# A recommender's interaction layer on one core: two embedding tables held on the chip by columns and picked from there, in place of one looked up by one-hot products

## The chip, the cores and the metric

The kernel runs on one core of a Trainium2 chip. The metric is device time in microseconds (us) of one execution; the same program is executed several times and the median is taken. Smaller is better.

## What is computed

For each of 2048 samples: a small MLP of 13 dense features gives a vector of 128, 26 tables of 6250 x 128 give one row each, and the 27 vectors are multiplied with each other pair by pair. The MLP's vector and the 351 products go through one projection to 512 outputs. All of it is in fp32; indices over 6249 are clamped to the last row.

```python
h = relu(dense @ W0 + b0); h = relu(h @ W1 + b1)     # 13 -> 512 -> 256
b_mlp_out = h @ W2 + b2                              # 256 -> 128
emb = vmap(lambda tbl, idx: tbl[idx])(emb_tables, emb_indices)   # (26, 2048, 128)
T = concatenate([b_mlp_out[:, None, :], transpose(emb, (1, 0, 2))], axis=1)
Z = einsum('bnd,bmd->bnm', T, T)
Z_flat = Z[:, row, col]                              # 351 pairs above the diagonal
return concatenate([b_mlp_out, Z_flat], axis=1) @ Wp + bp
```

## The kernel before, in words

The five engines have hand-written programs that meet at semaphores; nothing is planned by a tool, so the order in each `@block` is the order of execution. The batch is cut into 16 tiles of 128 samples. A loop over 8 steps holds two tiles ("slots" s = 0 and 1), each with buffers of its own.

**Lookup.** GpSimd gathers tables 0 to 24, one indirect DMA per table and tile (L256): 128 rows of 512 bytes into `rows[s]`, samples on partitions. It may begin a tile when TensorE has transposed the tile two before it (`transposed`). Table 23 (`BY_ROW`) of slot 1 is fetched by SP instead, one DMA per sample (L237), 32 at a time, after SP has loaded 32 row addresses into registers (L232); SP starts a step's 128 when VectorE has signalled `near_free` (L547). Table 25 lies in SBUF (`hot_table`, rows on partitions, in 50 cuts of 125). VectorE compares the indices of two tiles with the row numbers (L510, a 125x256 one-hot matrix per cut) and TensorE multiplies cut by cut (L282, 50 products of two passes each, into `hot_ps`), spread in between its other work; ScalarE copies the result (L434).

**A tile.** The tables are taken in 7 groups of up to 4. For each group TensorE waits for `gathered`, transposes the rows into one of two PSUM banks (L325), and VectorE (even groups, L543) or ScalarE (odd, L425) copies them to `vecT[s]`, which has 27 columns per sample: the MLP's vector and 26 rows. In slot 0 the MLP of both tiles runs between the groups (L297 to L304 on TensorE, L406 to L412 on ScalarE). Then TensorE forms the 27x27 products of each sample (L337, the "grams"), VectorE transposes them (L559), ScalarE packs the pairs (L442, L446), TensorE turns them (L350), VectorE copies them (L562), TensorE projects (L342, L355), and ScalarE copies the outputs (L453) and stores them (L455).

**The start.** The indices come in three pieces and are clamped and turned into row numbers on VectorE (L474 to L481); SP issues the pieces of `hot_table` (L217, ten transfers) and the projection's weights (L224, 43 transfers).

Of the kernel before, what the change touches and what calls it, by code (L numbers as in the profile page):

```python
# [19 lines left out]
def recommender_kernel(nc, dense, indices, w0, b0, w1, b1, w2, b2, tables, wp, bp, out):  # L20
    fp32 = mybir.dt.float32
    i32 = mybir.dt.int32
    u8 = mybir.dt.uint8
    ALU = mybir.AluOpType
# [26 lines left out]
    PICKED = TABLES - 1  # L51
    BY_ROW = PICKED - 2
    PIECES = [(0, 2), (2, 13), (13, PICKED)]
    CUT = 125
    CUTS = VOCAB // CUT
    SET = 5
    SETS = CUTS // SET
    RING = 2
    AHEAD = 5
    BESIDE = 3  # L60
    assert CUT * CUTS == VOCAB and SET * SETS == CUTS and SETS % RING == 0
    CUT_LOADS = 5
    LOADED = CUTS // CUT_LOADS
    EVEN = CUT // 16 * 16
# [8 lines left out]
    def group_tables(k):  # L73
        return range(k * GROUP, min(PICKED, (k + 1) * GROUP))

# [4 lines left out]
    with ctx:  # L80
# [13 lines left out]
        raw_idx = sb("raw_idx", [P, PICKED, TILES], i32)  # L94
        clamped = sb("clamped", [P, PICKED, TILES])
        table_i = sb("table_i", [P, PICKED], i32)
        table = sb("table", [P, PICKED])
        table_plus = sb("table_plus", [P, PICKED, TILES])
        row_idx = sb("row_idx", [P, PICKED, TILES], i32)
        limits = sb("limits", [P, 4])  # L100
        near_clamped = sb("near_clamped", [1, STEPS, P])
        near_wrapped = sb("near_wrapped", [1, STEPS, P])
        near_start = sb("near_start", [1, STEPS, P], i32)
        cut_i = sb("cut_i", [P, CUTS], i32)
        cut_row = sb("cut_row", [P, CUTS])
        hot_raw = sb("hot_raw", [P, BATCH], i32)
        hot_row = sb("hot_row", [P, STEPS + 1, SLOTS, P])
        hot_table = sb("hot_table", [CUT, CUTS, D])
        hot = sb("hot", [P, RING * SET, SLOTS * P])
        near_raw = hot[0:1, 0:BATCH // (SLOTS * P), :].rearrange("a r c -> a (r c)").bitcast(i32)  # L110
# [12 lines left out]
        rows = [sb(f"rows{s}", [P, PICKED, D]) for s in range(SLOTS)]  # L123
        vecT = [sb(f"vecT{s}", [P, P, N]) for s in range(SLOTS)]
        prod = sb("prod", [P, N + HALF, Q])
# [10 lines left out]
        hot_ps = ps("hot_ps", [P, 512])  # L136
        dense_ps = [mlp_ps, hot_ps]
# [16 lines left out]
        limits_ready = sem("limits_ready")  # L154
        cut_i_ready = sem("cut_i_ready")
# [105 lines left out]
        @block.tensor  # L261
        def _(pe):
            pe.wait_ge(ident_ready, 1)

            pe.wait_ge(dense_loaded, 16)

            for t in range(TILES):
# [323 lines left out]
```

## Time and profile before

| | |
|---|---|
| median of 3 runs | 513.0 us (512.6 to 514.66) |
| the profiled execution | 512.45 us, its span 510.6 us |
| TensorE matmul busy | 439.0 us, 86% of the span |
| GpSimd busy | 374.0 us, 73% |
| VectorE, ScalarE busy | 234.7 us (46%), 123.2 us (24%) |
| moved by DMA | 36.83 MB, mean 72 GB/s |
| mean granted TensorE clock | 0.977 of full speed |

The span runs from the first instruction to the last. An engine's busy time counts its own operations, not its waits, and not register, branch and DMA-issuing instructions; those stand in the trace under the queue's name (ACTq, DVEq, SPq). PE is TensorE, PEld its weight loads, ACT ScalarE, DVE VectorE, POOL GpSimd, SP the engine that only issues DMAs. The profile names an idle engine's releaser; "issue" means that it waited for nothing shown. A fp32 matmul in the program shows as two.

### The profile page before, as it was taken

To read this page: it belongs to the slowest core of one execution; us is meant where nothing else is said; L and a number is where in the kernel's file an instruction comes from. 1 tells how busy PE (TensorE), PEld (TensorE's weight loads), DVE (VectorE), ACT (ScalarE), POOL (GpSimd) and SP (SyncE) were. 2 spreads that over 40 slices of the span, in tenths; PEclk is the share of its full clock that TensorE was granted. 3 is DMA by queue.
4 is the path that set the end of the run, shared out by engine and by line. 5 is a ranking of instruction groups with operands and counts; after the bars stand their busy time and mean duration, and the time that the engine had idled before them with its cause. 6 is when DMAs were issued, how large, how long until landed. Compare 5 with 4: busy or idle time off the path is not lost.

```text
span 510.6 us, 16008 instructions
## 1 busy us (share of the span) xinstructions
PE 439.0 (86%) x5778; PEld 327.1 (64%) x5778; DVE 234.7 (46%) x587; ACT 123.2 (24%) x230; POOL 374.0 (73%) x400
## 2 busy tenths in 40 slices
PE   4579793798989999998989896998789987799966
PEld 2467672477766767686757775686566856567644
DVE  6976252353444526353545343453525525354234
ACT  3002230123322313223312331223213222123221
POOL 6777777777777777777777777777777777777760
PEclk9799997999999999999999999999989999999989
DMA  9984333343434343433334343333433334343330
GB/s 209 247 160 63 53 78 53 56 75 54 75 52 74 54 64 65 73 53 54 73 54 74 54 75 52 75 54 52 74 57 72 54 53 73 54 74 54 74 52 21
DMA packets 23325, 36.83 MB, mean 72 GB/s; under 512 B 11824, under 2 KB 13744, under 8 KB 23183
## 3 DMA queue, kind: packets, MB, share of 16 engines
q0 software_dynamic: 12544, 25.72, 33.7%
q1 hardware_dynamic: 5492, 4.84, 4.2%
q10 hardware_dynamic: 5276, 6.13, 3.8%
q8 instruction: 6, 0.10, 0.1%
q14 instruction: 7, 0.06, 0.0%
HBM read 32.45 MB, written 4.19 MB: 72 GB/s over the span
## 4 chain that ended last, share of the span: by engine, by line
POOL 73%; issue 23%; PE 2%; DMA 1%; POOLq 0%; ACT 0%; DVE 0%; DVEq 0%
POOL rows L256 73%; DMA rows<-in_L_rec_emb_tables_dram,row_idx 1%; PE out_ps L355 1%; PE gram_ps L337 0%; DMA raw_idx<-in_r_emb_indices_dram 0%; PE hot_ps L282 0%; POOLq L80 0%; PE out_ps L342 0%; PE trans_ps L325 0%; ACT out_sb L453 0%; ACT vecT L425 0%; PE pair_ps L350 0%; PE gram_ps L350 0%; DVE row_idx L481 0%; DVE table_plus L477 0%
## 5 line engine op out<-in xcount | busy, mean ns | idle before, releaser
L256 POOL DMA_INDIRECT rows<-in_L_rec_emb_tables_dram,row_idx x392 | 373.1, 952 | 121.3 <-issue 119.2
L282 PE MATMUL hot_ps<-hot,hot_table 125*128 125x256 f32 x850 | 216.6, 394 | 9.1 <-DVE hot L510 9.0
L282 PEld LDWEIGHTS hot_ps<-hot,hot_table 125*128 125x128 f32 x850 | 158.0, 196 | 49.0 <-issue 27.1
L510 DVE TENSOR_SCALAR hot<-hot_row,cut_row 125x256 f32 (+1 forms) x435 | 134.3, 374 | 28.0 <-PE hot_ps L282 27.1
L543 DVE COPY vecT<-trans_ps 128x512 f32<-128x512 f32 (+1 forms) x56 | 59.5, 1062 | 132.8 <-PE trans_ps L325 132.8
L425 ACT ACTIVATE vecT<-trans_ps 128x512 f32<-128x512 f32 (+1 forms) x56 | 60.5, 1079 | 127.5 <-PE trans_ps L325 127.5
L325 PE MATMUL trans_ps<-ident,rows 128*128 128x128 f32 x400 | 64.2, 278 | 23.1 <-DMA rows<-in_L_rec_emb_tables_dram,row_idx 15.4
L337 PE MATMUL gram_ps<-vecT 128*27 128x27 f32 x4096 | 59.5, 194 | 24.0 <-ACT vecT L412 7.6
L325 PEld LDWEIGHTS trans_ps<-ident,rows 128*128 128x128 f32 x400 | 50.2, 142 | 37.8 <-issue 18.4
L337 PEld LDWEIGHTS gram_ps<-vecT 128*27 128x27 f32 x4096 | 48.4, 104 | 38.8 <-issue 21.5
L559 DVE STREAM_TRANSPOSE prod<-gram_ps 128x864 f32<-128x864 f32 x16 | 17.3, 1083 | 74.3 <-PE gram_ps L337 74.3
L355 PE MATMUL out_ps<-wp_pair,pairT 117*128 117x512 f32 (+1 forms) x96 | 46.4, 600 | 0.0
L442 ACT ACTIVATE pairs<-prod 128x117 f32<-128x117 f32 x48 | 17.7, 399 | 97.2 <-DVE prod L559 96.7
L300 PE MATMUL mlp_ps<-h,w_sb 128*128 128x256 f32 x128 | 30.3, 379 | 0.0
L406 ACT ACTIVATE h<-mlp_ps 128x256 f32<-128x256 f32 x32 | 12.8, 401 | 68.6 <-PE mlp_ps L297 62.1
L300 PEld LDWEIGHTS mlp_ps<-h,w_sb 128*128 128x128 f32 x128 | 23.1, 190 | 2.5
L355 PEld LDWEIGHTS out_ps<-wp_pair,pairT 117*128 117x128 f32 (+1 forms) x96 | 15.6, 189 | 12.1 <-DVE pairT L562 5.6
L297 PE MATMUL mlp_ps<-features,w_sb 14*128 14x256 f32 x64 | 22.2, 426 | 1.1 <-DMA b_sb<-in_L_rec_b_dram 1.1
L453 ACT ACTIVATE out_sb<-out_ps 128x512 f32<-128x512 f32 x16 | 9.6, 597 | 47.5 <-PE out_ps L355 47.5
L342 PE MATMUL out_ps<-wp_mlp,vecT 128*128 128x512 f32 x32 | 19.0, 674 | 0.3 <-issue 0.3
L562 DVE COPY pairT<-gram_ps 117x128 f32<-117x128 f32 x32 | 9.3, 292 | 17.6 <-PE gram_ps L350 17.6
L297 PEld LDWEIGHTS mlp_ps<-features,w_sb 14*128 14x128 f32 x64 | 9.4, 182 | 10.8 <-issue 10.8
(46 smaller groups left out, 113.4 us busy)
## 6 DMA issues: line engine op xcount, KB each, us to landing
rows<-in_L_rec_emb_tables_dram SPq DMA_DIRECT2D x1024, 0.5 KB
rows<-in_L_rec_emb_tables_dram,row_idx POOLq DMA_INDIRECT x392, 2.5
out_dram<-out_sb ACTq DMA_DIRECT2D x16, 256.0 KB, 3.1
hot_table<-in_L_rec_emb_tables_dram SPq DMA_DIRECT2D x5, 560.0 KB
hot_raw<-in_r_emb_indices_dram ACTq DMA_DIRECT2D x1, 1024.0 KB, 9.0
w_sb<-in_L_rec_W_dram ACTq DMA_DIRECT2D x1, 512.0 KB
wp_pair<-in_L_rec_Wp_dram SPq DMA_DIRECT2D x14, 26.0 KB
hot_table<-in_L_rec_emb_tables_dram SPq DMA_DIRECT2D x5, 65.0 KB
```

The source lines that it names most:

```text
L256: pool.indirect_dma_start(out=rows[s][:, n, :], out_offset=None, in_=table_rows, in_offset=bass.IndirectOffsetOnAxis(ap=row_idx[:, n, t:t ...
L282: mm = pe.matmul(hot_ps[:, 0:SLOTS * P], hot_table[:, c, :], hot[0:CUT, c % (RING * SET), :], start=(c == 0), stop=(c == CUTS - 1))
L297: mm = pe.matmul(dst, w0_sb[:, c * P:(c + 1) * P], features[:, :], start=True, stop=True)
L300: mm = pe.matmul(dst, w1_sb[:, k, (c - K0) * P:(c - K0 + 1) * P], h0[:, k, :], start=(k == 0), stop=(k == K0 - 1))
L325: mm = pe.transpose(trans_ps[g % 2][:, n % GROUP, :], rows[s][:, n, :], ident[:, :])
L337: mm = pe.matmul(gram_ps[Q * j:Q * j + N, g // 16, (g % 16) * N:(g % 16 + 1) * N], v, v, start=True, stop=True)
L342: pe.matmul(out_ps[:, :], vecT[s][:, :, 0], wp_mlp[:, :], start=True, stop=False)
L355: return pe.matmul(out_ps[:, :], pairT[0:k, c, :], wp_pair[0:k, c, :], start=False, stop=(c == CHUNKS - 1))
L425: act.activation(vecT[s][:, :, 1 + GROUP * k:1 + GROUP * k + m].rearrange("d b n -> d n b"), trans_ps[1][:, 0:m, :], ACT.Copy).then_inc(co ...
L442: act.activation(pairs[:, c, :].rearrange("p (r k) -> p r k", k=HALF), src, ACT.Copy)\
L510: made = dve.tensor_scalar(hot[0:CUT, (q % RING) * SET + k, :], hot_row[0:CUT, bass.ds(i, 1), :, :].rearrange("q i s p -> q (i s p)"), cut ...
L543: dve.tensor_copy(vecT[s][:, :, 1 + GROUP * k:1 + GROUP * k + m].rearrange("d b n -> d n b"), trans_ps[0][:, 0:m, :]).then_inc(copied_dve, 1)
```

## The change

Tables 24 and 25 are both held in SBUF, turned: `columns[h]` has 128 partitions (the vector's elements) and 6250 columns (the rows), 25 KB a partition each. In place of a product, the vector of a sample is copied as one column into `vecT`: ScalarE does so for table 24, VectorE for table 25, 128 copies each per tile. The source address comes from a register.

- **Indices.** For tables 22, 24 and 25 VectorE also makes an index local to the table; TensorE transposes it (as products with the identity), ScalarE copies it to one partition: for tables 24 and 25 as 16-bit numbers, so that a 32-bit word holds two. An engine loads 16 words into registers for 32 copies (`load_picks`) and takes each half by a remainder and a shift.
- **The columns.** SP loads table 25 to a stage buffer in five pieces, and each piece of table 24 when TensorE has transposed those of table 25 that lie there. TensorE transposes four cuts of 125 rows into one of four PSUM banks; VectorE copies 7 of the 26 banks' fillings, ScalarE 19. TensorE, ScalarE and VectorE begin with tile 0 behind that.
- **A tile's picks** come in four chunks of 32. VectorE does its first chunk half before it waits for the grams of the tile before, half after its pair copies, and the others behind groups (0, 2, 4) in slot 0 and (0, 1, 3) in slot 1; ScalarE its first ahead of packing the tile before, its second around the output copy, the others behind groups (1, 3) and (0, 2). VectorE's are `tensor_copy`, ScalarE's `activation` with Copy. Tiles 0 and 1 stand in front of the loop, which now runs over steps 1 to 7.
- **Gathers.** GpSimd gathers tables 0 to 23; SP fetches table 22 for slot 1 from step 1 on, GpSimd in step 0. The last table (23) is a group by itself, the seventh; 20 to 22 are the sixth.
- The one-hot products, VectorE's compares and what prepared them are gone.

```diff
-    PICKED = TABLES - 1
-    BY_ROW = PICKED - 2
+    BY_ACT, BY_DVE = TABLES - 2, TABLES - 1
+    GATHERED = TABLES - 2
+    BY_ROW = GATHERED - 2
...
+    PER_WORD = 2
+    CHUNK = 32
+    PICKS = P // CHUNK
+    STEPS_ACT = ((1, 3), (0, 2))
+    STEPS_DVE = ((0, 2, 4), (0, 1, 3))
...
+            for k in range(CUT_LOADS):
+                load(0, k)
+            for k in range(CUT_LOADS):
+                sp.wait_ge(stage_turned, min(TURNS, -(-(k + 1) * LOADED // GROUP)))
+                load(1, k)
...
-                for n in [n for k in range(GROUPS) for n in pool_tables(s, k)]:
+                for n in [n for k in range(GROUPS) for n in (group_tables(k) if t < SLOTS else pool_tables(s, k))]:
...
+            for h in range(len(HELD)):
+                for c in range(CUTS):
...
+                    mm = pe.transpose(turn_banks[g % TURN_BANKS][:, place * CUT:(place + 1) * CUT], stage[:, c, :],
+                                      ident[0:CUT, 0:CUT])
...
-                            if k < SETS - AHEAD:
-                                hot_rows(i, (AHEAD + k) * SET, (AHEAD + k + 1) * SET)
-                        else:
-
-                            hot_rows(i + 1, BESIDE * (k + 1), min(BESIDE * (k + 2), AHEAD * SET - 2))
...
-                    pe.wait_ge(hot_copied, SLOTS * (i + 1))
+                    pe.wait_ge(picked_act, SLOTS * i + s + 1)
+                    pe.wait_ge(picked_dve, SLOTS * i + s + 1)
...
+            def pick(s, first, picks):
+                for p, column in enumerate(picks):
+                    made = act.activation(vecT[s][:, first + p, 1 + BY_ACT:2 + BY_ACT],
+                                          columns[HELD.index(BY_ACT)][:, bass.ds(column, 1)], ACT.Copy)
+                return made
...
+                    if k in STEPS_ACT[s]:
+                        made = pick(s, chunk * CHUNK, load_picks(i, s, chunk))
+                        chunk += 1
...
+                after = (i, 1) if s == 0 else (i + 1, 0)
+                pick(after[1], 0, load_picks(*after, 0))
+                act.wait_ge(turned, SLOTS * i + s + 2)
...
+                picks = load_picks(*after, 1)
+                pick(after[1], CHUNK, picks[0:CHUNK // 2])
+                act.wait_ge(projected, SLOTS * i + s + 1)
...
+                pick(after[1], CHUNK + CHUNK // 2, picks[CHUNK // 2:CHUNK])
...
+            def load_picks(i, s, chunk):
+                words = slice(chunk * CHUNK // PER_WORD, (chunk + 1) * CHUNK // PER_WORD)
...
+                return [within(pick) for word in pairs_of for pick in (word % (1 << 16), word >> 16)]
+
+            def pick(s, first, picks):
+                for p, column in enumerate(picks):
+                    made = dve.tensor_copy(vecT[s][:, first + p, 1 + BY_DVE:2 + BY_DVE],
+                                           columns[HELD.index(BY_DVE)][:, bass.ds(column, 1)])
+                return made
...
+                    if k in STEPS_DVE[s] and not first:
+                        made = pick(s, chunk * CHUNK, load_picks(i, s, chunk))
...
+                picks = load_picks(*after, 0)
+                pick(after[1], 0, picks[0:CHUNK // 2])
+                dve.wait_ge(gram_done, SLOTS * i + s + 1)
...
+                pick(after[1], CHUNK // 2, picks[CHUNK // 2:CHUNK])
...
-                        if s == 0 and k <= 2:
-                            hot_set(i, AHEAD + RING + k)
```

## Rows read from the trace of the kernel before

**Rows 1.** The page's part 4: the chain that ended last, by engine and line.
```profile
POOL 73%; issue 23%; PE 2%; DMA 1%; POOLq 0%; ACT 0%; DVE 0%; DVEq 0%
```

**Rows 2.** Lines and timeline of GpSimd: busy us, mean ns, idle before; start, length.
```profile
L256 POOL DMA_INDIRECT rows<-in_L_rec_emb_tables_dram,row_idx x392 | 373.1, 952 | 121.3 <-issue 119.2 <-DVE row_idx L481 2.1
...
3.57 1.11 POOL L256 DMA_INDIRECT rows<-in_L_rec_emb_tables_dram,row_idx  x1 [2.08 <-DVE row_idx L481]
...
494.97 0.94 POOL L256 DMA_INDIRECT rows<-in_L_rec_emb_tables_dram,row_idx  x1 [0.30 <-issue]
```

**Rows 3.** Windows and lines, two tiles near mid-span: PE, PEld, DVE, ACT, POOL busy.
```profile
192.20:254.40 62.20, 58.52 (x752) 44.43 (x750) 30.82 (x77) 17.48 (x32) 47.16 (x50) 1.00 0.38 62
...
L282 PE MATMUL hot_ps<-hot,hot_table 125*128 125x256 f32 x123 | 30.8, 384 | 0.5 <-DVE hot L510 0.5
```

**Rows 4.** The page's part 5: the one-hot products and compares.
```profile
L282 PE MATMUL hot_ps<-hot,hot_table 125*128 125x256 f32 x850 | 216.6, 394 | 9.1 <-DVE hot L510 9.0
...
L510 DVE TENSOR_SCALAR hot<-hot_row,cut_row 125x256 f32 (+1 forms) x435 | 134.3, 374 | 28.0 <-PE hot_ps L282 27.1
```

**Rows 5.** Instructions of lines L237 and L232 (ns min/median/max), then two transfers in the timeline.
```profile
L237 SPq MOVE rows<-in_L_rec_emb_tables_dram x1024: 29/29/42, 36.5 to 487.1; - x171
L237 SPq DMA_DIRECT2D rows<-in_L_rec_emb_tables_dram x1024: 218/225/338, 36.6 to 487.1; - x171
...
L232 SPq TENSOR_LOAD <-near_start x32: 2031/2040/2544, 34.5 to 475.0; - x32
...
182.15 0.54 SPq L237 DMA_DIRECT2D rows<-in_L_rec_emb_tables_dram  x2
```

**Rows 6.** VectorE's first memsets in the timeline; register instructions of L541, L510, L455.
```profile
1.17 0.12 DVE L465 MEMSET limits<- 128x1 f32 x3 [1.17 <-PEq L578]
...
L541 DVEq ALU_OP  x48: 40/40/40, 41.7 to 489.7; - x48
...
L510 DVEq FUSED_REGOPS  x16: 57/60/71, 38.8 to 461.7; - x16
...
L455 ACTq FUSED_REGOPS  x16: 37/37/37, 69.7 to 508.0; - x16
```

**Rows 7.** ScalarE's copies: lines by form, line L434, and two of those in the timeline.
```profile
L425 ACT ACTIVATE vecT<-trans_ps 128x512 f32<-128x512 f32 x48 | 57.1, 1189 | 95.7 <-PE trans_ps L325 95.7
...
L425 ACT ACTIVATE vecT<-trans_ps 128x128 f32<-128x128 f32 x8 | 3.4, 423 | 31.7 <-PE trans_ps L325 31.7
...
L434 ACT ACTIVATE vecT<-hot_ps x16: 477/488/494, 56.4 to 469.9; 128x128 f32<-128x128 f32 x16
...
233.09 0.74 ACT L434 ACTIVATE vecT<-hot_ps 128x128 f32<-128x128 f32 x2
```

**Rows 8.** VectorE: lines by form, then the last tile's stage behind the grams.
```profile
L543 DVE COPY vecT<-trans_ps 128x512 f32<-128x512 f32 x48 | 56.2, 1170 | 124.2 <-PE trans_ps L325 124.2
...
501.96 1.08 DVE L559 STREAM_TRANSPOSE prod<-gram_ps 128x864 f32<-128x864 f32 x1 [1.56 <-PE gram_ps L337]
503.94 0.29 DVE L562 COPY pairT<-pair_ps 117x128 f32<-117x128 f32 x1 [0.89 <-PE pair_ps L350]
504.61 0.29 DVE L562 COPY pairT<-gram_ps 117x128 f32<-117x128 f32 x1 [0.38 <-PE gram_ps L350]
505.63 0.29 DVE L562 COPY pairT<-gram_ps 117x128 f32<-117x128 f32 x1 [0.72 <-PE gram_ps L350]
```

**Rows 9.** The start: a window (last figure GB/s) and the first grams.
```profile
2.40:29.40 27.00, 14.61 (x62) 10.92 (x63) 23.76 (x46) 3.94 (x6) 20.05 (x20) 0.87 1.06 245
...
57.70 2.45 PE L337 MATMUL gram_ps<-vecT 128*27 128x27 f32 x149 [0.95 <-ACT vecT L412]
```

**Rows 10.** The end, timeline: the last tile's grams.
```profile
499.58 2.33 PE L337 MATMUL gram_ps<-vecT 128*27 128x27 f32 x256 [0.61 <-ACT vecT L425]
```

**Rows 11.** Timeline at 22 us: the longest gather and the VectorE operation beside it.
```profile
22.11 1.73 POOL L256 DMA_INDIRECT rows<-in_L_rec_emb_tables_dram,row_idx  x1 [0.30 <-issue]
...
21.86 1.15 DVE L522 TENSOR_SCALAR hot_row<-hot_raw,limits 128x1024 f32<-128x1024 int32 x1
```

More of the change, by code:

```diff
@@ L204, in recommender_kernel, with within, turned_by_dve, copied_by @@
         assert sum(load[3] for load in WP_LOADS) == CHUNKS * PAIRS
+        def within(pick):
+            return nc.s_assert_within(
+                pick, 0, VOCAB - 1,
+                skip_runtime_bounds_check_because="clamped to the table's rows by VectorE")
+        def turned_by_dve(g):
+            return g < TURNS and g % 2 == 0
+        def copied_by(g):
+            if turned_by_dve(g):
+                return columns_dve, g // 2 + 1
+            return columns_act, (g + 1) // 2 if g < TURNS else g + 1 - DVE_TURNS
         block = ctx.enter_context(nc.Block())
@@ L389, in _, with copy_dense @@
                 act.sem_inc(stored[s], 16)
-            act.wait_ge(ones_ready, 1)
-            for h in range(TILES // 4):
+            def copy_dense(h):
                 act.wait_ge(denseT_done, h + 1)
@@ new lines, in load_picks @@
+            def load_picks(i, s, chunk):
+                words = slice(chunk * CHUNK // PER_WORD, (chunk + 1) * CHUNK // PER_WORD)
+                _, pairs_of = nc.values_load_multi_w_load_instructions(
+                    column_idx[HELD.index(BY_ACT)][:, bass.ds(i, 1), s, words].rearrange("a b w -> a (b w)"),
+                    engines=[mybir.EngineType.Activation], min_val=0, max_val=(VOCAB - 1) * ((1 << 16) + 1),
+                    skip_runtime_bounds_check_because="two indices, each clamped to the table's rows by VectorE")
+                return [within(pick) for word in pairs_of for pick in (word % (1 << 16), word >> 16)]
@@ new lines, in _, with load_picks @@
+            dve.wait_ge(columns_dve, DVE_TURNS)
+            dve.wait_ge(columns_act, ACT_FIRST)
+            dve.wait_ge(idx_copied, 10)
+            dve.wait_ge(idx_padded, 2)
+            def load_picks(i, s, chunk):
+                words = slice(chunk * CHUNK // PER_WORD, (chunk + 1) * CHUNK // PER_WORD)
+                _, pairs_of = nc.values_load_multi_w_load_instructions(
+                    column_idx[HELD.index(BY_DVE)][:, bass.ds(i, 1), s, words].rearrange("a b w -> a (b w)"),
+                    engines=[mybir.EngineType.DVE], min_val=0, max_val=(VOCAB - 1) * ((1 << 16) + 1),
+                    skip_runtime_bounds_check_because="two indices, each clamped to the table's rows by VectorE")
+                return [within(pick) for word in pairs_of for pick in (word % (1 << 16), word >> 16)]
@@ L567 @@
+            for chunk in range(PICKS):
+                made = pick(0, chunk * CHUNK, load_picks(0, 0, chunk))
+            made.then_inc(picked_dve, 1)
+            tile(0, 0, True)
+            tile(0, 1, False)
+            with dve.Fori(1, STEPS) as i:
+                for s in range(SLOTS):
+                    tile(i, s, False)
 _INS = ['r_dense', 'r_emb_indices', 'L0_rec_W0', 'L0_rec_b0', 'L0_rec_W1', 'L0_rec_b1', 'L0_rec_W2',
```

401 lines of the change are left out of this document (205 added, 196 removed).

## The prediction, made before the changed kernel was built or run

> **What bounds the kernel now.** I read the chain that ended last first: 73% of it is GpSimd's gathers and 23% is "issue" [rows 1]. The lines view says what that is: 392 gathers, 373.1 us busy, and 119.2 us of gaps of 0.30 us in front of them, with no other engine as releaser except 2.1 us before the first [rows 2]. So GpSimd never waits after its start at 3.57 us: it issues a gather every (373.1 + 119.2) / 392 = 1.256 us until 495.9 us, and 14.7 us later the span ends [rows 2]. TensorE looks busy (58.5 of 62.2 us in a pair of tiles), but 30.8 us of that are the one-hot products of table 25 [rows 3], and GpSimd never waits for it.
>
> **What the change removes.** Table 24 leaves GpSimd's list and table 22 takes the place of 23 on SP's queue, where tiles 0 and 1 are now gathered by GpSimd: 24 x 16 - 7 = 377 gathers for 392. At 1.256 us that is 473.5 for 492.3 us, 18.8 us less. TensorE loses 850 matmuls (216.6 us) and VectorE 435 compares (134.3 us) [rows 4]: off the chain, so nothing by themselves. SP issues 896 row transfers for 1024; a step's 128 took about 50 us (0.32 us each and four register loads of 2.04 us) [rows 5], against some 59 us for two tiles afterwards, so SP stays behind cover, with about 5 us to spare after the rows have landed.
>
> **What it adds per tile.** 128 one-column copies on ScalarE (table 24) and 128 on VectorE (table 25), each with its address worked out in registers, and on both engines four register loads of 16 words. No row has any of these, so each is bounded.
> - A register load of 32 words takes SP 2.03 to 2.54 us [rows 5]. For 16 words: half of it (1.0) if it goes by word, all of it (2.0) if not. I take 1.3, nearer to the per-word end, because 32 words in 2.04 us is more than a fixed latency would need.
> - A copy on VectorE. Its place in the queue is at least 0.03 us: three one-column memsets took 0.12 us together, so at most 0.04 us from start to start, and I take 0.03. Its address needs low or high half, times four, plus base: I expect one fused register instruction, like the 57 to 71 ns ones in front of the compares, plus about 0.03 us until the next instruction starts, which is what SP shows between instructions (0.54 us for two transfers of 0.225 and one move of 0.029) [rows 5, 6]. 0.03 + 0.06 + 0.03 = 0.12; I take 0.125. Low end 0.10 (a 40 ns step), high end 0.24 (three steps of 40 ns, each with its 0.03, and the place in the queue).
> - A copy on ScalarE. Its fused step is 37 ns [rows 6], so 0.03 + 0.05 + 0.03 = 0.105 with a longer one. But the engine itself may need more: the strided copies of 512 and 128 columns took 1.189 and 0.423 us, a line that leaves 0.17 us at no columns. Two copies of 0.49 us in 0.74 us (starts 0.25 us apart) show that neighbours overlap [rows 7], so I take 0.105 and keep 0.17 as the high end.
> The Trainium skill (ScalarE: Activation LUTs, What ACT_TABLE_LOAD costs) has an ACTIVATE with immediates at 186 ns plus 0.833 ns an element and neighbours overlapping by about 93 ns. By that, an estimate from that page, a column would hold the engine 0.09 us, and the register steps would stay the longer part; the starts 0.25 us apart at 128 strided elements speak for overlap too.
>
> **A tile on VectorE.** 128 x 0.125 = 16.0; four loads 5.2; the stage behind the grams, which no pick can pass because it stands in order: transpose 1.08, then 0.89 + 0.29 + 0.38 + 0.29 + 0.72 + 0.29 = 2.86 with the three pair copies [rows 8]; the last small copy 0.4, as on ScalarE [rows 7]; about twelve register steps for waits at 0.07 = 0.9. The three large copies of 1.17 [rows 8] run while the sequencer loads registers, so at nothing; if that cover is gone they cost up to 3.5. The wait for the grams (2.33 us on TensorE [rows 10]) is covered by a load and 16 picks, 3.3. Sum 26.5, and I add 1.1 for waiting on ScalarE, which has 32 picks queued ahead of the packing that VectorE's pair copies need: 27.6.
> **A tile on ScalarE.** 128 x 0.105 = 13.4; loads 5.2; register steps 0.9; all its other operations 17.48 / 2 = 8.7 [rows 3], of which two large copies (2.4) lie beside register loads: 6.3. Sum 25.8. Without overlap (0.17) it is 34.1.
>
> **The start.** Now TensorE forms the first grams at 57.7 us [rows 9]. Afterwards GpSimd has tile 0 gathered by 3.6 + 24 x 1.256 = 33.7 and tile 1 by 63.9, but two tables of 3.2 MB come through one stage buffer. From 2.4 to 29.4 us the kernel moved 245 GB/s [rows 9]; 6.4 MB and the gathers beside it (128 rows of 512 bytes each 1.256 us, 52 GB/s) need 6.4 MB / 193 GB/s = 33 us, so the last piece lands near 36, and with its turns (ScalarE copies table 24's 13 banks at about 1.19 = 15.5 us, mostly while pieces arrive) ScalarE is free near 42. Tile 0 then needs from it four loads and 128 picks (18.6) and some 8 us of other copies [rows 3], one behind the other: its grams start near 70 us, 12 us later than now. GpSimd may begin tile 2 at 63.9 and tile 3 near 94 only once tiles 0 and 1 are transposed; I put 1 us of stall there (ends 0 and 6).
>
> **The sum has two lines, and the later one counts.** (a) GpSimd: 3.6 + 473.5 + 1 + 14.7 (TensorE's one-hot products leave the tail, but ScalarE's 32 picks enter ahead of the packing) = 492.8 us of span. (b) The engines that copy: grams of tile 0 at 70, fifteen more tiles of T, then 12.5 from the last grams to the end (11.0 now [rows 10], and 1.5 for ScalarE's picks): 82.5 + 15 T; T = 27.6 gives 496.5. They lie that close because the copying engines start a tile late and must catch up. The profiled execution was 512.45 us for a span of 510.6, and the median of the runs is 513.0, so 2.4 us go on top: 495 by (a), 499 by (b). I forecast 498. By (b) the change only breaks even at T = 28.5 us, though GpSimd's tile would be 29.6: a copying engine that merely keeps up with GpSimd (T = 29.6, 529 us) loses, because its late start is never caught up.
>
> **Rivals.**
> 1. VectorE's tile is the bound (slower). With a pick of 0.145 and a load of 1.6: 18.6 + 6.4 + 6.3 = 31.3, 82.5 + 15 x 31.3 + 2.4 = 554; with 0.135 and 1.5 it is 529. It decides from T = 28.5, a pick of 0.132. For it: the half-word needs one more operation than any address in the kernel before. Against: the fused steps are short. 0.32.
> 2. Even: T between 28.3 and 28.7, about 513. What GpSimd saves is eaten by the late start. 0.08.
> 3. ScalarE's copies don't overlap (0.17): T near 34, 82.5 + 15 x 34.1 + 2.4 = 596 us; the row with starts 0.25 us apart speaks against it. 0.05.
> 4. VectorE's plain copies hold up GpSimd. One gather took 1.73 us for 0.94 while a VectorE operation of 1.15 us read and wrote SBUF in parallel [rows 11]; the 435 compares did not (392 gathers, mean 952 ns) [rows 2]. If every column copy cost GpSimd its 0.06 us, a tile would take 29.6 + 7.7 and the kernel some 610 us. 0.05.
> The Trainium skill bears on rival 4: its page SBUF — State Buffer (Who interferes with whom) says that a VectorE copy in a two-port mode locks GpSimd out of the shared port pair, descriptor writing included, and VectorE: DVE Perf Modes (What auto-detection actually checks) wants an outermost dimension that is even or equal; one column has none, so I read it as one-port.
> 5. The change does less than it says (an address that the engine works out in three register instructions, pick 0.24 on VectorE): the same mechanism as rival 1 at its far end, T near 42 and over 700 us. 0.02, within neither range.
>
> **How the numbers follow.** Forecast 0.48 (T below 28.3, 495 to 510); rivals 0.32, 0.08, 0.05, 0.05, 0.02. A measurement of this kernel can tell about 0.5% from no change. Faster by over 0.5%: 0.48 plus 0.03 of rival 2, 0.51. Within 0.5%: 0.07 (0.05 of rival 2, 0.02 of rival 1). Slower: 0.42. The range reaches from line (a) without its stall and with 2 us less of tail, 492, to 558 of rival 1 at its slow side, and leaves out rivals 3 to 5 and what rival 1 has above. The forecast's own range is 493 to 510.
>
> **What would show it.** Right: 377 gathers in the same 1.256 us, a chain still by GpSimd, "issue" as its only releaser after tile 3, register instructions of some 60 to 75 ns and one-column copies 0.12 to 0.13 us apart on VectorE, register loads of 1.0 to 1.5 us, grams of tile 0 near 70 us and of the last near 484. Wrong: a GpSimd that waits for TensorE's transposes tile after tile (rival 1 or 3, told apart by which copying engine is never idle), or gathers whose mean is well above 952 ns (rival 4).

## The result, and the profile after

The changed kernel is slower by a quarter.

| | before | after |
|---|---|---|
| median (6 runs each, same chip) | 512.96 us (512.46 to 514.66) | 651.81 us (644.42 to 656.1) |
| ratio of the faster executions | | 1.264 [1.26, 1.268] |
| the profiled execution, its span | 512.45, 510.6 us | 656.1, 654.3 us |
| TensorE, GpSimd busy | 86%, 73% | 56%, 55% |
| VectorE, ScalarE busy | 46%, 24% | 64%, 67% |
| mean granted TensorE clock | 0.977 | 0.691 |

Two of the changed kernel's six executions (656.1, which is the traced one, and 655.75 us) lie over 1.5% above its fastest and are left out of the ratio, which leaves it a median of 648.5 us; from here on every kernel is taken in this way, and differences are against 648.5.

No engine is busy for more than two thirds of the span any more. The page of the changed kernel (its chain; groups as line, operation, count, busy us, mean ns, idle before and its releaser):

```profile
q14 instruction: 127, 1.04, 0.6%
...
PE 32%; DVE 20%; issue 19%; ACT 16%; DVEq 5%; ACTq 4%; DMA 3%; SPq 0%
...
L289 POOL DMA_INDIRECT rows<-in_L_rec_emb_tables_dram,row_idx x377 | 356.1, 945 | 234.8 <-PE trans_ps L373 120.3
L610 DVE COPY vecT<-columns 128x1 f32 x2080 | 319.6, 154 | 70.0 <-issue 49.0
L489 ACT ACTIVATE vecT<-columns 128x1 f32 x2112 | 296.9, 203 | 40.2 <-issue 27.5
L373 PE MATMUL trans_ps<-ident,rows 128*128 128x128 f32 x384 | 90.1, 378 | 96.0 <-DVE vecT L622 60.7
...
L348 PE MATMUL mlp_ps<-features,w_sb 14*128 14x256 f32 x64 | 34.5, 634 | 73.9 <-ACT h L470 72.2
...
L524 ACT ACTIVATE pairs<-prod 128x117 f32<-128x117 f32 x48 | 17.5, 395 | 60.9 <-DVE prod L638 60.4
```

GpSimd's gathers, 73% of the chain of before [rows 1], are gone from it. They are not slower, 945 ns for 952 [rows 2]; but GpSimd now stands for 120.3 us until TensorE has transposed a tile, and TensorE stands behind the copies of VectorE (L622) and of ScalarE (L470, the MLP's h). The column copies (L610, L489) are the two largest groups of the engines that copy. A record may overlap the next one, so their pitch is read from the timeline, and the register work from the instructions of each line (ns min/median/max; L602 and L481 are the register loads):

```profile
L610 DVEq FUSED_REGOPS  x2080: 90/95/111, 29.1 to 651.1; - x190
...
L489 ACTq FUSED_REGOPS  x2112: 72/76/94, 47.6 to 653.6; - x192
...
L602 DVEq TENSOR_LOAD <-column_idx x65: 1095/1101/1581, 27.7 to 641.0; - x65
...
L481 ACTq TENSOR_LOAD <-column_idx x66: 1007/1022/1209, 46.4 to 646.9; - x66
```

An address step is one fused instruction, as forecast, but of 95 and 76 ns, where the fused steps of before took 57 to 71 and 37 [rows 6]. The loads are somewhat cheaper than the 1.3 us taken. The first and the last grams, in TensorE's timeline, answer to [rows 9, 10]:

```profile
80.79 1.45 PE L386 MATMUL gram_ps<-vecT 128*27 128x27 f32 x75 [5.97 <-ACT vecT L489]
...
641.76 3.21 PE L386 MATMUL gram_ps<-vecT 128*27 128x27 f32 x256 [5.60 <-DVE vecT L622]
```

So a tile takes (641.8 - 80.8) / 15 = 37.4 us, not 27.6, and the grams of tile 0 start at 80.8, not 70. The forecast's own line (b) with these two gives 80.8 + 15 x 37.4 + 12.5 + 1.8 = 656, the time of the traced execution (12.5 from the last grams to the end of the span, as forecast; 1.8 from the span to the time). What is to be explained is a tile of 37.4 us. Two tiles after [rows 3], in the windows view (PE, PEld, DVE, ACT, POOL busy, then granted clock):

```profile
199.20:274.40 75.20, 41.08 (x613) 26.90 (x612) 50.08 (x271) 49.50 (x280) 44.03 (x47) 0.70 0.30 50
```

The two tiles of a step don't last alike. VectorE's timeline, from the stage behind slot 0's grams to that behind slot 1's:

```profile
237.65 1.08 DVE L638 STREAM_TRANSPOSE prod<-gram_ps 128x864 f32<-128x864 f32 x1 [2.78 <-PE gram_ps L386]
...
241.52 2.61 DVE L610 COPY vecT<-columns 128x1 f32 x16
245.86 3.44 DVE L610 COPY vecT<-columns 128x1 f32 x21 [1.73 <-issue]
249.66 1.80 DVE L610 COPY vecT<-columns 128x1 f32 x11 [0.36 <-issue]
251.42 1.16 DVE L622 COPY vecT<-trans_ps 128x512 f32<-128x512 f32 x1
252.81 5.25 DVE L610 COPY vecT<-columns 128x1 f32 x32 [0.23 <-issue]
258.02 1.16 DVE L622 COPY vecT<-trans_ps 128x512 f32<-128x512 f32 x1
...
266.51 2.62 DVE L610 COPY vecT<-columns 128x1 f32 x16 [0.63 <-issue]
270.88 1.08 DVE L638 STREAM_TRANSPOSE prod<-gram_ps 128x864 f32<-128x864 f32 x1 [1.75 <-PE gram_ps L386]
```

In slot 1 (33.2 us) VectorE waits for others for 1.75 us at the grams and, as forecast, 2.0 us at its three pair copies, and otherwise always has work, its register loads counted: 32 picks take 5.25 us, 0.165 each, and each large copy is followed 1.4 us after its start by picks, so it does hide a register load, as the sum assumed. ScalarE's timeline of slot 0 in the same step:

```profile
202.57 2.26 ACT L489 ACTIVATE vecT<-columns 128x1 f32 x16 [0.67 <-ACT out_sb L537]
208.14 0.38 ACT L470 ACTIVATE h<-mlp_ps 128x256 f32<-128x256 f32 x1 [3.31 <-issue]
209.83 0.39 ACT L470 ACTIVATE h<-mlp_ps 128x256 f32<-128x256 f32 x1 [1.30 <-PE mlp_ps L348]
210.87 1.18 ACT L503 ACTIVATE vecT<-trans_ps 128x512 f32<-128x512 f32 x1 [0.66 <-PE trans_ps L373]
212.17 4.47 ACT L489 ACTIVATE vecT<-columns 128x1 f32 x32
...
229.03 0.47 ACT L473 ACTIVATE h<-mlp_ps,b_sb 128x256 f32<-128x256 f32 x1 [3.40 <-PE mlp_ps L351]
...
238.77 0.40 ACT L524 ACTIVATE pairs<-prod 128x117 f32<-128x117 f32 x1 [2.30 <-DVE prod L638]
...
272.00 0.40 ACT L524 ACTIVATE pairs<-prod 128x117 f32<-128x117 f32 x1 [5.62 <-DVE prod L638]
```

Slot 0 holds all of the MLP's copies and, at 204.8 us, the loop's jump, behind which ScalarE stands for 3.31 us with nothing to wait for. By the starts of the grams, slot 1 takes 34.1 us in nearly every step, slot 0 40.3 to 44.0. In slot 1 ScalarE is early (5.62 us of waiting for `prod`). TensorE's wait in front of the grams says the same for all 16 tiles (line L386: who ended it, us, times):

```profile
  DVE vecT L622: 43.2, 8
  ACT vecT L476: 6.3, 7
  ACT vecT L489: 6.0, 1
```

VectorE ended it in the eight tiles of slot 1, ScalarE in the eight of slot 0.

### The profile page after: what moved, and what is told of

Its sections match the earlier page's. It is cut to its first block, busy times and chain, and to the rows that moved or that the text cites. A ratio compares the mean times of both kernels' runs of the same rounds, so it can differ in the third digit from the quotient of the medians.

```text
span 654.3 us, 22348 instructions
## 1 busy us (share of the span) xinstructions
PE 368.0 (56%) x5092; PEld 241.9 (37%) x5092; DVE 418.1 (64%) x2225; ACT 436.6 (67%) x2356; POOL 356.9 (55%) x384
## 4 chain that ended last, share of the span: by engine, by line
PE 32%; DVE 20%; issue 19%; ACT 16%; DVEq 5%; ACTq 4%; DMA 3%; SPq 0%
DVE vecT L610 16%; PE gram_ps L386 10%; ACT vecT L489 10%; PE out_ps L400 5%; DVEq L602 5%; PE mlp_ps L351 4%; PE trans_ps L373 3%; ACTq L481 3%; PE mlp_ps L348 3%; DVE prod L638 3%; DMA stage<-in_L_rec_emb_tables_dram 2%; PE mlp_ps L355 2%; ACT pairs L524 2%; PE gram_ps L395 1%; DVE vecT L622 1%
## 5 line engine op out<-in xcount | busy, mean ns | idle before, releaser
L289 POOL DMA_INDIRECT rows<-in_L_rec_emb_tables_dram,row_idx x377 | 356.1, 945 | 234.8 <-PE trans_ps L373 120.3
L610 DVE COPY vecT<-columns 128x1 f32 x2080 | 319.6, 154 | 70.0 <-issue 49.0
L489 ACT ACTIVATE vecT<-columns 128x1 f32 x2112 | 296.9, 203 | 40.2 <-issue 27.5
L373 PE MATMUL trans_ps<-ident,rows 128*128 128x128 f32 x384 | 90.1, 378 | 96.0 <-DVE vecT L622 60.7
L373 PEld LDWEIGHTS trans_ps<-ident,rows 128*128 128x128 f32 x384 | 62.5, 193 | 133.7 <-DVE vecT L622 67.6
L386 PE MATMUL gram_ps<-vecT 128*27 128x27 f32 x4096 | 70.4, 213 | 65.8 <-DVE vecT L622 43.2
L622 DVE COPY vecT<-trans_ps 128x512 f32<-128x512 f32 (+2 forms) x56 | 57.1, 1019 | 71.5 <-PE trans_ps L373 48.0
L386 PEld LDWEIGHTS gram_ps<-vecT 128*27 128x27 f32 x4096 | 59.2, 124 | 81.1 <-DVE vecT L622 55.1
L348 PE MATMUL mlp_ps<-features,w_sb 14*128 14x256 f32 x64 | 34.5, 634 | 73.9 <-ACT h L470 72.2
L503 ACT ACTIVATE vecT<-trans_ps 128x512 f32<-128x512 f32 (+2 forms) x56 | 57.6, 1029 | 18.6 <-PE trans_ps L373 18.6
L351 PE MATMUL mlp_ps<-h,w_sb 128*128 128x256 f32 x128 | 53.1, 588 | 21.6 <-ACT h L473 21.6
L524 ACT ACTIVATE pairs<-prod 128x117 f32<-128x117 f32 x48 | 17.5, 395 | 60.9 <-DVE prod L638 60.4
L351 PEld LDWEIGHTS mlp_ps<-h,w_sb 128*128 128x128 f32 x128 | 37.3, 305 | 31.2 <-ACT h L473 23.8
L638 DVE STREAM_TRANSPOSE prod<-gram_ps 128x864 f32<-128x864 f32 x16 | 17.3, 1083 | 39.3 <-PE gram_ps L386 37.4
L470 ACT ACTIVATE h<-mlp_ps 128x256 f32<-128x256 f32 x32 | 12.2, 380 | 37.7 <-PE mlp_ps L348 20.4
```

What stands on the lines that cost most here:

```text
L289: pool.indirect_dma_start(out=rows[s][:, n, :], out_offset=None, in_=table_rows, in_offset=bass.IndirectOffsetOnAxis(ap=row_idx[:, n, t:t ...
L348: mm = pe.matmul(dst, w0_sb[:, c * P:(c + 1) * P], features[:, :], start=True, stop=True)
L351: mm = pe.matmul(dst, w1_sb[:, k, (c - K0) * P:(c - K0 + 1) * P], h0[:, k, :], start=(k == 0), stop=(k == K0 - 1))
L373: mm = pe.transpose(trans_ps[g % 2][:, n - first_of(k), :], rows[s][:, n, :], ident[:, :])
L386: mm = pe.matmul(gram_ps[Q * j:Q * j + N, g // 16, (g % 16) * N:(g % 16 + 1) * N], v, v, start=True, stop=True)
L489: made = act.activation(vecT[s][:, first + p, 1 + BY_ACT:2 + BY_ACT], columns[HELD.index(BY_ACT)][:, bass.ds(column, 1)], ACT.Copy)
```

## The experiments

Theory A at the outset: a tile is a chain through both copying engines, each making the other wait. Rival B: VectorE's own work is the tile (the forecast's first rival). Rival C: GpSimd's gathers are held up. C falls at once: the gathers are 945 ns in the changed kernel and 944 to 946 in e1 to e4. The first four kernels are single executions beside one of the kernel before at 513.64 us; all others were timed on three further chips, where the kernel before had medians of 512.9 to 515.1. "Tile" is what a tile lasts in mid-run by the starts of the grams, "jump" the time from the loop's branch to the next instruction of that engine.

| run | us | ratio | tiles: slot 1, slot 0 | jump, VectorE / ScalarE |
|---|---|---|---|---|
| after | 648.5 | 1.264 [1.26, 1.268] | 34, 41 | 2.8 to 4.1 / 2.5 to 3.3 |
| e1_no_picks | 491.4 | | 28.6, 30 (GpSimd's pace) | 0.1 / 0.2 |
| e2_no_dve_picks | 609.5 | | 28, 42 | 0.1 / 2.7 to 3.2 |
| e3_no_act_picks | 601.7 | | 33.5, 36 | 3.4 to 3.7 / 0.2 |
| e4_fixed_addr | 516.1 | | 24, 35 | 0.06 / 0.08 |
| e5_act_late | 661.1 | 1.287 [1.282, 1.293] | 34, 42 | 2.8 to 4.0 / 2.5 to 3.5 |
| e6_half_picks | 499.3 | 0.972 [0.969, 0.974] | 25, 30 | 0.3 / 0.2 |
| e7_one_index_a_word | 616.3 | 1.197 [1.191, 1.203] | 31.5, 39.5 | 2.8 to 3.1 / 2.5 to 3.4 |
| e8_times_one | 653.7 | 1.275 [1.270, 1.280] | 34.5, 40 | 3.3 to 3.6 / 2.5 to 3.8 |
| e9_unrolled | 621.8 | 1.213 [1.210, 1.215] | 33, 37 | none |
| e10_unrolled_one_index | 587.6 | 1.146 [1.140, 1.151] | 30.4, 36 | none |
| e11_dummy_products | 662.8 | 1.293 [1.287, 1.298] | 34, 43 | 3.0 to 4.3 / 2.8 to 3.3 |
| e12_even_act | 630.8 | 1.228 [1.222, 1.235] | 34, 38 | 3.4 to 3.8 / 2.5 to 3.4 |
| e13_even_unrolled_one | 567.6 | 1.101 [1.096, 1.106] | 30.7, 33.7 | none |

**1. Whose picks? (e1 to e3)**

```diff
-                for p, column in enumerate(picks):
-                    made = dve.tensor_copy(vecT[s][:, first + p, 1 + BY_DVE:2 + BY_DVE],
-                                           columns[HELD.index(BY_DVE)][:, bass.ds(column, 1)])
-                return made
+                n = len(picks)
+                return dve.tensor_copy(vecT[s][:, first:first + n, 1 + BY_DVE], columns[HELD.index(BY_DVE)][:, 0:n])
```

(e2; e3 does the same on ScalarE, e1 on both; the register loads go with them.)

> Leaves out the lookup of tables 24 and 25: each chunk of one-column copies, on ScalarE and on VectorE, is one copy of 16 or 32 neighbouring columns at a fixed address, without register loads and address steps. The start (both tables loaded, turned and copied) stays. Theory A (the tile time of 37.4 us is a chain that runs through the picks of both engines): the tile falls to GpSimd's 29.6 us or below, GpSimd waits for nothing after tile 3, about 495 to 505 us. Rival B (VectorE's own work is the whole bound): the same here. Rival C (the gathers themselves have become slower beside the column copies): also about 500, with gathers shorter than in the changed kernel (mean below 945 ns).

> Leaves out the lookup of table 25 alone: VectorE's chunks become one wide copy each, ScalarE's 128 picks a tile stay. Theory A: the chain keeps ScalarE's part, the MLP's copies behind its picks above all, so the tile lands between, 31 to 34 us, and the kernel at 550 to 600 us. Rival B: with VectorE's 26 us of picks gone GpSimd paces, 495 to 515 us.

> Leaves out the lookup of table 24 alone: ScalarE's chunks become one wide copy each, VectorE's 128 picks a tile stay. Theory A: between, 32 to 35 us a tile, 560 to 610 us, and the two slots' tiles become alike, for the MLP's copies no longer wait behind picks. Rival B: VectorE's work is as before, so nothing changes, 635 to 655 us with slots still at 34 and 41 us.

Without picks GpSimd sets the pace and waits for nobody: 491.4 us, a little under line (a)'s 495. So the gathers' side of the forecast held, and the loss comes with the picks. Either engine's picks alone cost 110 us or more, and both 157. Rival B is refuted: without VectorE's picks 609.5 us were measured where it had 495 to 515. But plain A falls short too (it had 550 to 600 for e2): the two losses do not add. ScalarE's picks alone (e2) give a mean tile of 34.4 us, VectorE's alone (e3) 34.7, both together 37.4, and e2 shows where: its slot 1 falls to 28 us, its slot 0 stays at 42. The page of e2 and of e3, the chain that ended last:

```profile
PE 33%; ACT 31%; issue 19%; ACTq 8%; DMA 5%; DVE 3%; SPq 1%
```

```profile
DVE 41%; issue 21%; PE 19%; DVEq 11%; DMA 3%; ACT 3%; SPq 1%; ACTq 0%
```

**2. The copy or its address? (e4)**

```diff
+                return range(CHUNK)
...
-                                           columns[HELD.index(BY_DVE)][:, bass.ds(column, 1)])
+                                           columns[HELD.index(BY_DVE)][:, 97 * column:97 * column + 1])
```

> Leaves out the right choice of columns: all 256 one-column copies a tile stay, but at fixed addresses, without register loads and address steps. If the address steps are what makes a pick long (0.165 us on VectorE, 0.138 on ScalarE), copies come 0.03 to 0.08 us apart on VectorE and 0.09 to 0.11 on ScalarE, and the kernel takes 500 to 540 us; the difference to e1 is what the copies themselves cost. If the engines' own time of a small copy (0.154 and 0.203 us) were the limit, copies stay 0.14 to 0.20 us apart and the kernel above 600 us. Code per tile is halved too, so a stall at the loop's end of 2.5 to 4 us should shrink if it is code loading.

All 4192 copies are still there, in 516.1 us. The instructions of their two lines in e4 (ns min/median/max):

```profile
L612 DVE COPY vecT<-columns x2080: 132/143/189, 26.6 to 510.5; 128x1 f32<-128x1 f32 x190
...
L490 ACT ACTIVATE vecT<-columns x2112: 180/188/239, 45.1 to 513.6; 128x1 f32<-128x1 f32 x192
```

They overlap: from start to start 0.060 us on VectorE and 0.093 on ScalarE, for 0.165 and 0.1375 with an address from a register. Copying costs 516 - 491 = 25 us, the register work 648.5 - 516 = 132: loads, address steps, and, since the jump falls to 0.06 us with a body half as long, the jump.

**3. What does a second index in a word cost? (e7)**

```diff
-    PER_WORD = 2
+    PER_WORD = 1
...
-                return [within(pick) for word in pairs_of for pick in (word % (1 << 16), word >> 16)]
+                return [within(word) for word in pairs_of]
```

> Nothing is left out: each index has a 32-bit word of its own, an engine loads 32 words for 32 copies, and takes no remainder or shift. The load should go from 1.0 to 1.1 us to some 2.0 (SP's of 32 words takes 2.04). If the remainder and shift are what made the register step 95 ns on VectorE and 76 on ScalarE, the steps fall to about 60 and 40 ns, copies come 0.13 and 0.10 us apart, and a tile changes by 4 x 1.0 - 128 x 0.035 = -0.5 us on each engine: 635 to 655 us, no real gain. If the step keeps its length (one fused instruction whatever is in it), each tile has 4 us more on both engines: 690 to 720 us.

```profile
L610 DVEq FUSED_REGOPS  x2080: 46/46/46, 28.6 to 612.2; - x190
...
L489 ACTq FUSED_REGOPS  x2112: 5/37/43, 47.8 to 614.9; - x192
...
L602 DVEq TENSOR_LOAD <-column_idx x65: 2099/2103/2523, 26.2 to 602.8; - x65
```

Faster than the changed kernel by 32 us, and 19 under the nearer expectation. The remainder or shift makes the step 49 ns longer on VectorE, 39 on ScalarE; copies come 0.115 and 0.098 us apart. A load of 32 words takes 2.10 us on VectorE for 1.10 of 16: by the word. A tile saves 128 x 0.049 = 6.3 us on VectorE and pays 4.0, net 2.3, and 15 x 2.3 is 35 us. My expectation had the plain step at 60 ns, after [rows 6], and it is 46.

**4. The jump (e9, e10)**

```diff
-            with act.Fori(1, STEPS) as i:
+            for i in range(1, STEPS):
...
-            with dve.Fori(1, STEPS) as i:
+            for i in range(1, STEPS):
```

> Nothing is left out: on ScalarE and VectorE the loop over steps 1 to 7 is written out, so that neither jumps back. If the 2.5 to 4.1 us between the jump and the next instruction are a fetch of the loop's beginning, which straight code has ahead of time, both engines lose 3 us a step, the tiles of slot 0 fall from 41 to 36 to 38 us and the time to 620 to 635 us. If code that long is fetched too slowly whichever way it is written, the waits turn up in other places as issue time and the time stays 640 to 656 us, or rises.

> Nothing is left out: the written-out loops with one index a word. The single index took 35 us off (616). If the jumps' waits are worth 15 to 30 us and add up with it, 585 to 600 us; if the waits go elsewhere, 610 to 618. Either way more than the 513 of the kernel before, because a table's column then still costs VectorE 0.115 + 0.066 us and ScalarE 0.098 + 0.061 with its share of the load, 128 times a tile.

27 us, and 61 with one index a word, for 32 + 27: they add up. Not all of the 27 are the jumps'. VectorE's six stand for 22 us in the changed kernel; written out, it also has 168 register instructions fewer that worked on the loop's counter, 9.2 us in sum, and ScalarE 210, 9.6 us. ScalarE's timeline of e9, over the place where the jump was (3.31 us there in the changed kernel):

```profile
200.31 2.27 ACT L489 ACTIVATE vecT<-columns 128x1 f32 x16 [0.52 <-ACT out_sb L537]
202.48 0.36 ACT L470 ACTIVATE h<-mlp_ps 128x256 f32<-128x256 f32 x1
```

**5. The order of ScalarE's chunks (e5, e12, e13)**

```diff
-    STEPS_ACT = ((1, 3), (0, 2))
+    STEPS_ACT = ((5, 6), (0, 2))
```

> Nothing is left out: ScalarE's third and fourth chunk of slot 0 move from behind groups 1 and 3 to behind groups 5 and 6, so that its MLP copies no longer stand behind 64 picks. If a tile's time is a chain through the engines, TensorE waits less for h (now 72 us of waits at the hidden layer in the profile), the tiles of slot 0 fall from 41 to some 35 us, those of slot 1 stay at 34, and the time is 605 to 625 us. If instead each engine's own sum of work sets the tile, the order within it is worth nothing: 640 to 655 us.

A miss for both: 661 us, slower by 12. TensorE's waits in e5:

```profile
PE gram_ps L386 <- ACT vecT L489: 78.1, 7, 15.8
...
PE mlp_ps L348 <- ACT h L470: 40.7, 8, 6.2
```

The wait at the MLP fell from 72 to 41 us as meant, and 78 us of waiting for ScalarE's picks took its place at the grams. Slot 0 is as long as ScalarE's whole work there, whatever its order. So the theory became D: a tile lasts as long as the later engine needs in that slot; ScalarE in slot 0, VectorE in slot 1. The two kernels with one engine's picks bear it out: the later of 41.6 (e2) and 36.3 us (e3) in slot 0, and of 28.0 and 33.3 in slot 1, give a mean of 37.2 over the fifteen tiles, and 37.4 was measured with both. Then a chunk must leave slot 0 for the place where ScalarE waited 5.6 us:

```diff
-                chunk = 2
+                chunk = 2 if s == 1 or first else 3
...
-                    if k in STEPS_ACT[s]:
+                    if k in (STEPS_ACT[s] if s == 1 or first else STEPS_ACT[s][1:]):
...
                 pick(after[1], 0, load_picks(*after, 0))
+                if s == 1:
+                    pick(after[1], 2 * CHUNK, load_picks(*after, 2))
```

> Nothing is left out, and every chunk is still picked: ScalarE's third chunk for slot 0's tile moves from behind group 1 of that tile to the end of the tile before it, ahead of the packing, where ScalarE waits 5.6 to 6.1 us for prod. If a tile lasts as long as the later of the two copying engines takes in that slot (slot 0: ScalarE, with the MLP's copies and their waits; slot 1: VectorE), slot 0 falls from 41 to 35 or 36 us, slot 1 stays at 34 to 35, and the time is 605 to 625 us. Moving the chunks within slot 0 (the run before with late picks) gave nothing, as this theory has it. If instead what is moved only turns up as a later start of slot 1's packing, slot 1 rises by the same 5 us and the time stays 640 to 656.

> Nothing is left out: the same move, with the loops of ScalarE and VectorE written out and one index a word (together 587 us). There slot 0 lasts 36 and slot 1 30.4 us, so the move can give 4 to 5 us a pair of tiles: 545 to 570 us if the slots' unevenness is a cause of its own beside the two others, 580 to 590 if it is the same loss counted twice. In no case below 513, the kernel before: with 80 us to the first grams and 12 us behind the last the break-even is 28 us a tile.

(e13 is e10 with this move.) 18 us off (648.5 to 630.8, short of the 605 to 625 expected), and 20 off e10 (587.6 to 567.6, inside the 545 to 570): D holds, but its size was put too high for the first. Slot 0 fell to 38 us, not 35 or 36. ScalarE's waits in e12:

```profile
ACT pairs L526 <- DVE prod L640: 20.8, 14, 3.0
```

60.4 us of waiting for `prod` became 20.8: ScalarE's slack is mostly used. Slot 0 could not reach 35 in any case, as VectorE by itself takes 36 there (e3), with a jump of 3.5 us of its own; what holds the last 2 us was not looked into. I had taken VectorE's 34 us of slot 1 for both slots.

**6. Half the picks (e6)**

```diff
             def load_picks(i, s, chunk):
+                if chunk >= PICKS // 2:
+                    return range(CHUNK)
...
+                if first >= P // 2:
+                    n = len(picks)
+                    return dve.tensor_copy(vecT[s][:, first:first + n, 1 + BY_DVE], columns[HELD.index(BY_DVE)][:, 0:n])
```

(and the same on ScalarE.)

> The picks of samples 64 to 127 of both tables, with their register loads, are replaced by wide copies of the first columns (their values are wrong, their place in the order is kept). With no picks the time was 491, with all of them 650. If the time is a straight line in the picks, 565 to 575 us. If the picks only count from where the chain through VectorE and ScalarE is longer than the 29.4 us a tile that GpSimd needs (its gathers of 1.25 us), half of them nearly fit: 64 x 0.165 + 2 x 1.1 = 12.8 us on VectorE and 64 x 0.1375 + 2 x 1.05 = 10.9 on ScalarE, tiles of 29 to 31 us, 500 to 535 us, with GpSimd waiting in slot 0 at most.

499.3 us, just under the 500 to 535 expected: the first half of the picks costs 8 us over e1, the second 149. In e6 a tile takes 27.5 us on average, under GpSimd's 29.4, and the page shows GpSimd back at its own pace:

```profile
L289 POOL DMA_INDIRECT rows<-in_L_rec_emb_tables_dram,row_idx x377 | 355.9, 944 | 121.2 <-issue 113.5
```

**7. The form of the copy, and the clock (e8, e11)**

```diff
-                    made = dve.tensor_copy(vecT[s][:, first + p, 1 + BY_DVE:2 + BY_DVE],
-                                           columns[HELD.index(BY_DVE)][:, bass.ds(column, 1)])
+                    made = dve.tensor_scalar(vecT[s][:, first + p, 1 + BY_DVE:2 + BY_DVE],
+                                             columns[HELD.index(BY_DVE)][:, bass.ds(column, 1)],
+                                             one[:, :], None, ALU.mult)
```

> Nothing is left out: VectorE's column copies become products with a one from SBUF, which undoes the second half of the change. At a fixed address a plain copy came every 0.060 us, with an address step every 0.165 us: if the sequencer's step sets the pace, the form of the copy does not matter, and copies stay 0.165 us apart and the time 640 to 656 us. If the form matters (an operand more to set up), copies come 0.18 us or more apart and the time is 660 to 690. If plain copies had held up GpSimd, gathers would now be shorter than 1.249 us apart; I expect no change there.

The page of e8:

```profile
L612 DVE TENSOR_SCALAR vecT<-columns,one 128x1 f32 x2080 | 355.4, 214 | 48.8 <-issue 48.7
```

A product takes 214 ns for 154, but starts 0.168 us apart for 0.165, so most of the longer record disappears behind the address step. The kernel's 653.7 us (648.0 to 656.6) overlap the changed kernel's spread, and its ratio of 1.275 is 1% above 1.264, which was taken at another time: a plain copy in place of a product is worth 1% at most.

```diff
                         if s == 0:
                             mlp_block(i, k)
+                        beside(1)
```

(`beside` is one product of 128x256 with the identity into an idle bank.)

> Nothing is left out, one thing is added: a product of 128x256 with the identity ahead of each group's transposes, into a bank that nobody reads, 224 in all, of some 0.39 us at the full clock. They keep TensorE busier while it waits. If the low clock (0.70 granted, 0.98 before) is a part of the loss, the granted clock rises to 0.75 to 0.85, the transposes, MLP products and grams shorten, and the time falls by 10 to 25 us to 625 to 640. If the clock only follows the waits and costs little on the chain, the time is 650 to 670 us with the added products on top.

The granted clock rose from 0.69 to 0.74, less than expected, and the transposes' mean fell from 378 to 348 ns:

```profile
L380 PE MATMUL trans_ps<-ident,rows 128*128 128x128 f32 x384 | 83.3, 348 | 73.3 <-DVE vecT L629 51.4
...
L345 PE MATMUL spare_ps<-columns,ident 128*128 128x256 f32 x224 | 94.1, 511 | 0.0
```

The time rose by 14 us: the added products cost more on the chain than the clock gave back. How much of the loss is the clock's stays open. The trace of the changed kernel bounds it. TensorE's work on the chain that ended last is 210 us, 120 of them in stretches at the lower of the two levels of its granted clock (1.2 of 2.4 GHz). 37 of the 120 are grams, and these don't follow the clock: one tile's take 5.6 us from 231.69 us on, at a granted clock of 1.00, and 4.9 from 265.94 on, at 0.53. If all of the other 83 us took half as long, which is an estimate, 42 us would come off at most.

## Why the prediction was wrong, step by step

**Right.** 377 gathers at an unchanged pace (median 1.249 us from start to start, forecast 1.256), the removal's worth (e1: 491 us), one fused instruction for each address, loads of 1.0 to 1.5 us (1.10 and 1.02), large copies hidden by loads, 12.5 us behind the last grams, the sign of being wrong (a GpSimd that waits for TensorE's transposes, 120 us), and that GpSimd would not suffer from column copies: rival 4 is refuted by 945 ns a gather. The reading that the later of two lines counts and that, with first grams near 70 us, a tile of 28.5 us decides was right too: e6 (first grams at 70.8, 27.5 us a tile, faster than before) and e4 (69.2, 28.9, even) stand on either side of it. With the 80.8 us of the changed kernel the tile that decides is 27.9.

**Wrong: "a tile on VectorE, 27.6".** With VectorE's picks alone a tile takes 34.7 (e3), 7.1 more:
- "I take 0.125" for a pick: 0.165 measured, 128 x 0.040 = 5.1 us. "One fused register instruction, like the 57 to 71 ns ones" counted the instruction and not what is in it: with the half-word's remainder or shift it takes 95 ns, without it 46 (e7). The row chosen as nearest had neither form. This term alone puts the forecast over its break-even.
- The loads, 4 x 0.2 = 0.8 us less than forecast.
- The jump, not in the sum at all: 3.5 us six times, 1.4 a tile over fifteen. In the kernel before, VectorE's and ScalarE's stood for 0.1 to 0.3 us.
- "The wait for the grams (2.33 us on TensorE [rows 10]) is covered": the 2.33 us are the last tile's. In mid-run of e3 they take 4.6 us from first to last, and VectorE waits for them for 26.2 us in all, 1.7 a tile:

```profile
DVE prod L638 <- PE gram_ps L386: 26.2, 15, 3.0
```

Together 7.4 for the 7.1.

**Wrong: "a tile on ScalarE, 25.8".** Its pick is 0.1375, not 0.105 (4.2 us a tile), it has the jump as well, and above all its work was averaged: "17.48 / 2 = 8.7" spreads over both tiles what stands in slot 0, the MLP's copies, and leaves out ScalarE's waits for the MLP's products (47.5 us in all in e2, 3.0 a tile). With ScalarE's picks alone a tile takes 34.4 us (e2). With its slot 0 at 41 and VectorE's slot 1 at 34, the maximum is taken tile by tile, and the mean of the maxima, 37.4, is above either engine's mean (34.4 and 34.7). That is the other 2.7 us, and e12 got back 18 of their 41 us.

**Wrong: "the grams start near 70 us".** 80.8, and not by the picks: without any it is 62.4 (e1), so they cost 18.4, and the forecast had 18.6. From e1's timelines, ScalarE's first work on tile 0 and the first grams:

```profile
44.48 0.26 ACT L490 ACTIVATE vecT<-columns 128x32 f32<-128x32 f32 x1
...
62.41 2.95 PE L386 MATMUL gram_ps<-vecT 128*27 128x27 f32 x198 [0.89 <-ACT vecT L490]
```

ScalarE is through with the columns at 44.5 us, not 42, and tile 0 then takes 18 us without its picks, where the forecast had "some 8 us of other copies": it counted the copies and not ScalarE's idle stretches between them, 11 us, most of them behind the MLP's products.

**The sum.** (7.1 + 2.7) x 15 + 10.8 = 158 us, less 0.6 for the step from span to time (1.8 for 2.4); line (b) had 499, and 499 + 157 = 656. The range ended at 558 because its slow end, rival 1, varied the pick and the load and kept the rest. Rival 1 named the direction and the engine of slot 1, with a pick of 0.145 at most; the measured pick lay between it and rival 5's 0.24. With all measured terms but the jump and the uneven slots, line (b) gives 82.5 + 15 x (27.6 + 5.1 - 0.8) + 2.4 = 563, near that end; the other 93 us, the start, the jump, the wait for the grams and the uneven slots, stand in no sum of the prediction.

**The jump.** The trace shows 561 instructions on VectorE and 582 on ScalarE from one branch to the next and a jump of 2.5 to 4.1 us; with 301 and 322 (e6) or 289 and 310 (e4) it is 0.06 to 0.36 us. The instruction queue moves 127 packets for 7 in the kernel before; but it moves 77 in e4, which doesn't stand at its jumps, and 106 in e9, which has none on these two engines, so this count alone doesn't tell a stall. The Trainium skill (Runtime: NRT & Kernel Launch, Instruction fetch mechanics) states that an engine such as these holds two pages of 256 instructions, fetches ahead only in sequence, and stalls on a taken branch whose target lies outside. The traces agree for VectorE and ScalarE, on either side of 512; SP's loop of 267 instructions, which stands at its jump too, is not settled by them (see the end). By that page the stall could have been forecast from the change alone, as the two loops' bodies hold 256 picks with 256 address steps.

**What is left.** Index arithmetic 32 us, the loops 27, uneven slots 18: e13 without the three is at 567.6, 81 us under the changed kernel, so they nearly add up. It is still 52 us above before. Even so a column costs VectorE 0.115 + 2.10 / 32 = 0.18 us with its share of the load and ScalarE 0.098 + 1.96 / 32 = 0.16, 43.5 us a tile together. With the forecast's sizes for the other work (6.3 on VectorE, 6.3 and 0.9 on ScalarE, large copies hidden by loads) that is 57.0, an estimate, and two engines that break even at 28.5 us have just 57 (55.8 with first grams at 80.8), if neither ever waits for TensorE; in e13 they take 2 x 32.0. I see no order of these picks that beats the kernel before, though only these were run. Half of them would (e6), but the other half then needs a gather for each tile, which is what the change took from GpSimd, or the one-hot products on TensorE, which with one table's is busy for 58.5 us in two tiles [rows 3], as long as GpSimd's own pace of 2 x 29.4; that was not tried.

## What to carry to other kernels

Cost an operation with an address from a register by the register instruction and by what is in it, not by the operation: here one column cost VectorE 0.06 us at a fixed address, 0.115 with a plain index and 0.165 with half a word. When two engines alternate over tiles, sum each engine's work per tile as it stands in the code, waits included, and take the maximum tile by tile; a mean over tiles hides the tile that decides. And count the instructions of a loop's body when a change unrolls hundreds into it.

## What was unexpected of the hardware

- A remainder or shift inside a fused register instruction costs as much as the rest of it: 46 to 95 ns on VectorE, 37 to 76 on ScalarE.
- Neighbouring one-column copies overlap by half or more: records of 143 and 188 ns, starts 60 and 93 ns apart (e4).
- A register load goes by the word, 1.10 us for 16 and 2.10 for 32 on VectorE, 1.02 and 1.96 on ScalarE, 59 to 63 ns for each further word.
- SP's loop, with 267 instructions in the body, now stands for 2.5 to 2.9 us at its jump, where in the kernel before, with 268, it stood for 0.23. Why is open: its place relative to the pages may differ, which was not looked into. SP has 0% of the chain.
- TensorE's grams of one tile take 4.9 us at a granted clock of 0.53 and 5.6 at 1.00 in mid-run of the changed kernel, and 3.2 at 0.50 in the last tile, with no gather beside them: something other than the clock sets their length, and it was not looked into.
